# A graph layer's stage between two layers split into four groups, with sums read from PSUM and counts per two units

## The chip, the cores and the metric

The kernel runs on one core of a Trainium2 chip. The engines named here are PE (the matrix engine, with its weight loads as a row of their own), DVE (vector), ACT (scalar), POOL (GpSimd) and SP, whose queue issues the transfers. The metric is the time of one execution on the device in microseconds (us). Before the change three runs took 1261.73, 1264.82 and 1264.86 us, median 1264.82.

## The reference

There are 4096 nodes with 128 features each, `x`, and an adjacency matrix `adj` of 4096 x 4096 bits with about 16 neighbours a row. Two layers follow each other, each behind a normalisation and a rectification:

```python
h = jnp.maximum(_layernorm(x), 0.0)
x = x + masked_max(h, adj)        # per node the maximum of h over its neighbours, 0 if it has none
h = jnp.maximum(_layernorm(x), 0.0)
x = x + gat(h, adj, W, a)         # 4 heads of 32 features
```

and the second layer is

```python
Wh = (h @ W).reshape(N, 4, 32)
e = s_src[:, None, :] + s_dst[None, :, :]          # from Wh and the vector a
e = jnp.where(e >= 0, e, 0.2 * e)
e = jnp.where(adj[:, :, None] > 0, e, -9e15)
h_prime = jnp.einsum('ijh,jhd->ihd', softmax(e, axis=1), Wh)
return elu(h_prime.reshape(N, 128))
```

## The kernel before, in words

All instructions are placed by hand. Each engine has one queue in order, engines wait for each other by semaphores, and a block's end is a barrier of all engines.

**First layer.** A unit is 1024 targets (a group) by 512 sources (a window of four blocks of 128); there are 32 units, `NU`. For each block of 128 sources PE counts, by a matmul with the triangular `rank_w`, the rank of every neighbour in its column of the mask (`code`, line 304, copied by ACT at 248). DVE picks the neighbours of rank 0 and 1 (541), PE fetches their features by a matmul (319), DVE takes the maximum into `acc` (560). What has a higher rank, over the four blocks of a unit, is ranked again (336, 338, 256), picked (549), fetched (350) and its maximum taken (569). What even then is left over is rare: DVE picks it (474), PE fetches it (364), DVE takes the maximum (482), under a branch. The branch hangs on bits: every four units SP copies the last row of the codes (193), DVE reduces them to counts (`count`, 580 to 599) and PE and DVE load the bits (395, 604). The order is written as a loop over `t` (a unit's time) and `s` (eight steps of it). Unit `t`'s near neighbours are at time `t`, the second ranking one or two steps of `t` later, the leftovers `LATE` = 6 later. So the loop runs on after the last unit: this is the tail.

**Stage between the layers.** A block of its own: PE transposes `acc` (697), DVE adds it to `xs`, takes mean and variance (758 to 778), ACT takes the root (814) and normalises (822; DVE does one half at 786), PE transposes back (718), ACT rectifies into `h2t`, PE multiplies by `W` (732), DVE and ACT copy the result into `wh` (746). DVE and POOL reduce the maxima for a flag that chooses the form of the second layer.

**Second layer, `factored_attention`.** A preparation makes from `wh` the weighted values in three f16 pieces and two more for the negative slope (`vals`), with POOL for one product (933), and the source's rows `s` by PE and ACT (958, 982), stored and read back by SP, behind the masks. Then come 8 sweeps (4 groups of 1024 targets, 2 pairs of heads each). In a sweep, for each of 32 blocks of sources, ACT makes steps (1161), DVE makes from them and the mask the matrix `hmat` (1204 where both heads come from ACT, 1207 and 1210 in a mixed block), and PE adds for each of 8 target blocks three matmuls into a bank (1138 twice, 1141). `hmat` has 4 buffers, the steps have 3. After a sweep the 8 banks are copied to SBUF, half by ACT and half by DVE (1103), and DVE adds up the pieces in ten operations spread over the next sweep (`add_up`), with the exponential on ACT (1172, 1174) and the output (1260, 1262) in every second sweep:

```python
if c == 1:
    clear(s - 1)
if 4 <= c < 4 + 2 * PARTS and c % 2 == 0:
    add_up(s - 1, (c - 4) // 2)
if c == 28 and s % NP == 0:
    output(s // NP - 1)
```

## Time and profile before

| | |
|---|---|
| median of three runs | 1264.82 us |
| the profiled run | 1261.12 us, span 1259.5 us |
| PE busy | 1132.3 us, 90% of the span |
| DVE busy | 1128.9 us, 90% |
| ACT busy | 873.0 us, 69% |
| POOL busy | 66.1 us, 5% |
| mean granted clock of PE | 0.964 |

The profile records one execution. Busy time is that of the datapaths; branches and waits are not in it. The clock is the share of PE's full clock of 2.4 GHz that was granted; 0.5 is its lower level of 1.2 GHz. In a timeline a bracket tells the idle time of that engine ahead of the row, and what ended it. Times in the timelines count from the start of the span.

### The profile page before, as it was taken

What the parts mean: (1) busy time and instruction counts of PE and PEld (TensorE: products, weight loads), DVE (VectorE), ACT (ScalarE), POOL (GpSimd) and SP (SyncE); (2) the same over time, 40 slices, a digit from 0 to 9 for tenths busy, and PEclk for the clock granted to TensorE, in tenths of its full rate; (3) what the DMA queues carried; (4) which work ended last, traced back from release to release, by engine and by line L of the source; (5) the groups of instructions that cost most, each with busy time, mean ns of one, the idle gap of its engine ahead of it and who ended that gap; (6) DMA issues with size and microseconds to landing.
All of it is one profiled execution on the core that took longest, in us unless ns stands there. A gap on an engine that the chain in (4) does not pass through costs nothing. (4 is left out here: it accounts for less than half of the span.)

```text
span 1259.5 us, 24935 instructions
## 1 busy us (share of the span) xinstructions
PE 1132.3 (90%) x9291; PEld 731.7 (58%) x9291; DVE 1128.9 (90%) x1443; ACT 873.0 (69%) x1142; POOL 66.1 (5%) x59
## 2 busy tenths in 40 slices
PE   3999999999999999899997372999999998999993
PEld 0344444444344444344443142999998998999893
DVE  6999999999899999799996478899999999999996
ACT  4766666656466566366631055999999999999993
POOL 3930000000000000000000004000000000000000
PEclk9999999999999999999999677899999999999997
DMA  8655455454355454445300025013403321250000
GB/s 279 220 171 183 136 169 171 148 163 139 122 181 179 140 170 143 140 135 168 102 35 2 2 90 232 17 35 135 169 2 113 141 102 40 104 202 12 18 2 18
DMA packets 36998, 148.90 MB, mean 118 GB/s; under 512 B 6645, under 2 KB 11381, under 8 KB 30709
## 3 DMA queue, kind: packets, MB, share of 16 engines
q1 hardware_dynamic: 36856, 147.02, 34.3%
q8 instruction: 88, 1.44, 0.5%
q14 instruction: 54, 0.43, 0.1%
HBM read 111.22 MB, written 35.72 MB: 117 GB/s over the span
## 5 line engine op out<-in xcount | busy, mean ns | idle before, releaser
L1138 PE MATMUL psum<-vals,hmat 128*128 128x165 f16 x4096 | 431.3, 237 | 41.1 <-DVE hmat L1204 26.2
L1141 PE MATMUL psum<-vals,mask 128*128 128x132 f16 x2048 | 423.0, 222 | 0.0
L1138 PEld LDWEIGHTS psum<-vals,hmat 128*128 128x128 f16 x4096 | 317.4, 97 | 52.0 <-DVE hmat L1204 30.2
L560 DVE TENSOR_TENSOR acc<-psum,acc 128x1024 f32<-128x1024 f32 x256 | 313.1, 1223 | 25.9 <-PE psum L319 14.4
L319 PE MATMUL psum<-pick,hparts 128*128 128x512 f16 x1024 | 267.1, 384 | 0.0
L350 PE MATMUL psum<-rest_pick,hparts 128*128 128x512 f16 x1024 | 251.4, 379 | 4.1 <-DVE acc L569 4.1
L248 ACT CAST code<-psum 128x512 f16<-128x512 f32 x256 | 150.0, 586 | 142.4 <-PE psum L304 142.2
L256 ACT CAST rest_code<-psum 128x512 f16<-128x512 f32 x256 | 151.5, 592 | 123.5 <-PE psum L338 123.4
L1161 ACT ACTIVATE step<-wh,dbig 128x1024 bf16<-128x1024 f32 x200 | 210.6, 1140 | 8.6 <-DVE hmat L1210 8.6
L1161 ACT ACTIVATE step<-srow,dbig 128x1024 bf16<-128x1024 f32 x200 | 210.3, 1138 | 9.0 <-PEq L943 5.8
L1141 PEld LDWEIGHTS psum<-vals,mask 128*128 128x128 f16 x2048 | 203.6, 99 | 0.0
L1204 DVE TENSOR_TENSOR hmat<-step,mask 128x2048 f16<-128x2048 bf16 x144 | 174.8, 1218 | 19.8 <-ACT step L1161 17.5
L319 PEld LDWEIGHTS psum<-pick,hparts 128*128 128x128 f16 x1024 | 100.6, 99 | 124.0 <-issue 8.5
L350 PEld LDWEIGHTS psum<-rest_pick,hparts 128*128 128x128 f16 x1024 | 99.6, 98 | 120.3 <-issue 6.0
L238 ACT CAST mask_t<-adjs 128x1024 f16<-128x1024 int32 x128 | 133.7, 1048 | 0.0
L304 PE MATMUL psum<-mask_t,rank_w 128*128 128x512 f16 x256 | 99.4, 388 | 21.3 <-ACT mask_t L238 13.9
L338 PE MATMUL psum<-rest,rank_rest 128*128 128x512 f16 x256 | 97.4, 380 | 0.0
L569 DVE TENSOR_TENSOR acc<-psum,acc 128x1024 f32<-128x1024 f32 x64 | 78.0, 1219 | 7.2 <-PE psum L350 5.6
L541 DVE TENSOR_SCALAR pick<-code 128x2048 f16<-128x2048 f16 x128 | 84.4, 701 | 0.0
L549 DVE TENSOR_SCALAR rest_pick<-rest_code 128x4096 f16<-128x4096 f16 x64 | 78.7, 1229 | 0.5 <-ACT rest_code L256 0.5
L1210 DVE TENSOR_TENSOR hmat<-step,mask 128x1024 f16<-128x1024 bf16 x112 | 76.6, 684 | 0.9 <-ACT step L1161 0.9
L336 PE MATMUL psum<-rest,count_rest 128*128 128x512 f16 x192 | 73.0, 380 | 1.9 <-ACT rest_code L256 1.7
(142 smaller groups left out, 714.9 us busy)
## 6 DMA issues: line engine op xcount, KB each, us to landing
adjs<-in_adj_t SPq DMA_DIRECT2D x128, 512.0 KB, 3.9
mask_t_dram<-mask_t SPq DMA_DIRECT2D x32, 1024.0 KB, 6.6
mask<-mask_t_dram SPq DMA_DIRECT2D x16, 2048.0 KB, 7.2
srow<-s_dram SPq DMA_DIRECT2D x4, 1024.0 KB, 5.3
wh<-s_dram SPq DMA_DIRECT2D x4, 1024.0 KB, 10.5
out_x<-wh SPq DMA_DIRECT2D x4, 512.0 KB, 3.2
last_row<-rest_code SPq DMA_DIRECT2D x64, 1.0 KB, 2.1
xs<-in_x SPq DMA_DIRECT2D x1, 256.0 KB, 3.0
```

What stands on the lines that cost most here:

```text
L238: nc.scalar.copy(mask_t[u % 2][:, q, :], adjs[q][:]).then_inc(mask_ready, 1)
L248: nc.scalar.copy(code[half][:, q, s * GW:(s + 1) * GW], code_ps).then_inc(code_ready, 1)
L256: nc.scalar.copy(rest_code[u % RING][:, k // 4, k % 4, :], rest_code_ps).then_inc(rest_code_ready, 1)
L304: nc.tensor.matmul(code_ps, rank_w[:], mask_t[u % 2][:, q, s * GW:(s + 1) * GW], start=True, stop=True).then_inc(coded, 1)
L319: last = nc.tensor.matmul(near_ps[s % 2][:, side * GW:(side + 1) * GW], hparts[:, WIN * window(u) + q, k, :], pick[half][r][:, q % 2, side ...
L338: nc.tensor.matmul(rest_code_ps, rank_rest[:], part(q), start=(q == 0), stop=True, skip_group_check=True).then_inc(rest_coded, 1)
L350: last = nc.tensor.matmul(rest_ps[:, side * GW:(side + 1) * GW], hparts[:, WIN * window(u) + q, k, :], rest_pick[r][:, side, q, :], start= ...
L560: nc.vector.tensor_tensor(acc_of(u), near_ps[s % 2], acc_of(u), ALU.max).then_inc(maxed, 1)
L1138: nc.tensor.matmul(banks[b][:, k * CH:(k + 1) * CH], m[:, k, b * P:(b + 1) * P], vals[:, c, 2 * a + k, :], start=(c == 0 and k == 0), stop ...
L1141: last = nc.tensor.matmul(banks[b][:, 2 * CH:CO], mask[:, c, b * P:(b + 1) * P], vals[:, c, 2 * a:2 * a + 2, CB:CH], start=False, stop=(c ...
L1161: nc.scalar.activation(step[n % NSB][:, k, :], srow[a][:, k, :], ACT.Relu, bias=dbig[:, c, 2 * a + k:2 * a + k + 1], scale=BIG).then_inc(s ...
L1204: nc.vector.tensor_tensor(m[:], st[:], mask[:, c, :].unsqueeze(1).to_broadcast([P, 2, IW]), ALU.min).then_inc(hmat_ready, 1)
```

## The change

1. **Stage between the layers.** Its block is gone. Its work is issued inside the first layer's loop, per group of 1024 targets: `turn` (transpose, sum, statistics), `normal` (normalisation and transpose back) and `values` (the product with `W`, its copies, and the source rows, which are now stored to memory group by group from here). `middle` places them for groups 0 to 2 at the steps `n = 8 * (t - NU) + s` given in `TURN`, `NORMAL` and `VALUES`, in the loop's tail. Group 3 follows behind the loop.
2. **Counts** are taken per two units (`UB`), so that a unit's leftovers come four units' time behind it instead of six (`LATE`); the ring of codes has five slots instead of seven. The tiles for `adj` lie in `wh`.
3. **Sums from PSUM.** The copies of the banks are gone. DVE takes the sums out of PSUM in two halves of four banks (`take`), right after the sweep; four more operations follow in the next sweep. The weight of the negative slope is negated, and `positive` makes its negative back for the third matmul, which now adds into the columns that the first two have written. At the ends of a sweep PE goes by halves of the targets over two blocks of sources. The exponential and the output are earlier in the sweep and apart. The count of mixed blocks goes from 14 to 15 of 32.
4. **Preparation.** The source rows (958, 982, their store) are gone from it.

The diff, cut to its core and moved to the left:

```diff
-    RING = 7
-    LATE = 6
-    HB8 = 8
+    RING = 5
+    LATE = 4
+    UB = 2
+    HB8 = 2 * UB
...
+TURN, NORMAL, VALUES = {4: 0, 10: 1, 12: 2}, {11: 0, 15: 1, 19: 2}, {13: 0, 17: 1, 21: 2}
+WEIGHTS, SOURCES, SQUARES = 0, 2, 13
+LASTG = NIG - 1
...
+def middle(t, s, turn, normal, values):
+    n = 8 * (t - NU) + s
+    if n in TURN:
+        turn(TURN[n])
+    if n in VALUES:
+        values(VALUES[n])
+    if n in NORMAL:
+        normal(NORMAL[n])
...
+WH_BANKS = (7, 4, 5)
...
+        for gr in range(NIG):
+            sp.wait_ge(s_sb, 2 * (gr + 1))
+            sp.dma_start(s_dram[:, gr * IW:(gr + 1) * IW], s_rows[:, gr % 2, :]).then_inc(s_out[gr % 2], 16)
         for i in range(2):
             sp.wait_ge(mask_out[i], 16 * (NU // 2))
+            sp.wait_ge(s_out[i], 16 * (NIG // 2))
...
+    def root(gr):
+        r = slice(gr * G8, (gr + 1) * G8)
+        act.wait_ge(var2_ready, 2 * gr + 1)
+        nc.scalar.activation(rstd[:, r], rstd[:, r], ACT.Sqrt).then_inc(sqrt2_done, 1)
+    def normal(gr):
+        act.wait_ge(var2_ready, 2 * gr + 2)
+        if gr >= 2:
+            act.wait_ge(h2t_ps, 2 * (gr - 1))
+        mine = range(1 if gr == LASTG else 2)
+        for k in mine:
+            for b in range(GB * k, GB * (k + 1)):
+                c = gr * G8 + b
+                last = nc.scalar.activation(h2[:, gr % 2, b, :], xs[:, c, :], ACT.Relu,
+                                            bias=mean_rstd[:, c:c + 1], scale=rstd[:, c:c + 1])
+            last.then_inc(h2_by_act, 1)
+        for k in mine:
+            g = 2 * gr + k
+            act.wait_ge(h2t_ps, g + 1)
+            nc.scalar.activation(h2t[:, g * GW:(g + 1) * GW], banks[2 + k], ACT.Relu).then_inc(h2t_by_act, 1)
...
+    def values(gr):
+        for n in range(PAIRS * gr + 1, PAIRS * (gr + 1), 2):
+            act.wait_ge(wh_ps, n + 1)
+            copy_wh(nc.scalar.copy, n).then_inc(wh_by_act, 1)
+        if gr >= 2:
+            act.wait_ge(s_out[gr % 2], 16 * (gr // 2))
+        for k in range(2):
+            act.wait_ge(s_ps, 2 * gr + k + 1)
+            nc.scalar.copy(s_rows[:, gr % 2, k * GW:(k + 1) * GW], banks[2 + k][0:H, :]).then_inc(s_sb, 1)
...
+    def turn(gr):
+        if gr == 0:
+            pe.wait_ge(maxed, 8 * NU)
+            pe.wait_ge(rest_maxed, 2 * (NU - NWIN))
+            pe.wait_ge(slot_free, NU - NWIN)
+        if gr == LASTG:
+            pe.wait_ge(rest_maxed, 2 * NU)
+            pe.wait_ge(slot_free, NU)
+        for k in range(2):
+            g = 2 * gr + k
+            if gr > 0:
+                pe.wait_ge(x1_done, g - 1)
+            for j in range(GB):
+                b = GB * g + j
+                last = nc.tensor.transpose(banks[k][:, j * P:(j + 1) * P], acc[:, b * P:(b + 1) * P], ident[:])
+            last.then_inc(x1_ps, 1)
...
+    def normal(gr):
+        if gr == 0:
+            pe.wait_ge(wt_sb, 1)
+            pe.wait_ge(wa_sb, 1)
+        for k in range(2):
+            g = 2 * gr + k
+            if g < NG - 1:
+                pe.wait_ge(h2_by_act, g + 1)
+            else:
+                pe.wait_ge(h2_by_vec, 1)
+            if gr > 0:
+                pe.wait_ge(s_sb, g - 1)
+            for j in range(GB):
+                last = nc.tensor.transpose(banks[2 + k][:, j * P:(j + 1) * P], h2[:, gr % 2, GB * k + j, :],
+                                           ident[:])
+            last.then_inc(h2t_ps, 1)
...
+    def values(gr):
+        if gr == 0:
+            pe.wait_ge(rest_code_ready, 8 * NU)
+            pe.wait_ge(rest_maxed, 2 * NU)
+        for n in range(PAIRS * gr, PAIRS * (gr + 1)):
+            turned(n // 2)
+            before = n - 3
+            if before >= 0:
+                if before % 2 == 0:
+                    pe.wait_ge(wh_by_vec, before // 2 + 1)
+                else:
+                    pe.wait_ge(wh_by_act, before // 2 + 1)
+            for k in range(2):
+                c = 2 * n + k
+                last = nc.tensor.matmul(banks[WH_BANKS[n % 3]][:, k * E:(k + 1) * E], h2t[:, c * P:(c + 1) * P],
+                                        w_ext[:], start=True, stop=True)
+            last.then_inc(wh_ps, 1)
+        for k in range(2):
+            g = 2 * gr + k
+            nc.tensor.matmul(banks[2 + k][0:H, :], w_ext[:, F:F + H], h2t[:, g * GW:(g + 1) * GW],
+                             start=True, stop=True).then_inc(s_ps, 1)
...
             if j == 3:
                 fetch_more(t - LATE, half)
+            if 8 * (t - NU) + s == WEIGHTS:
+                pe.wait_ge(ident_built, 1)
+                pe.wait_ge(w_in, 16)
+                pe.wait_ge(maxed, 8 * NU)
+                nc.tensor.transpose(banks[3][:, 0:P], w_ext[:, 0:F], ident[:]).then_inc(wt_ps, 1)
+            if 8 * (t - NU) + s == SOURCES:
+                pe.wait_ge(wt_sb, 1)
+                pe.wait_ge(a_in, 16 * 2 * H)
+                nc.tensor.matmul(banks[2][:, 0:2 * H], wt[:], a_diag[:], start=True, stop=True).then_inc(wa_ps, 1)
+            middle(t, s, turn, normal, values)
+    turn(LASTG)
+    normal(LASTG)
+    values(LASTG)
...
+    def turn(gr):
+        blocks = range(gr * G8, (gr + 1) * G8)
+        r = slice(gr * G8, (gr + 1) * G8)
+        for g in range(2 * gr, 2 * gr + 2):
+            vec.wait_ge(x1_ps, g + 1)
+            view = xs[:, GB * g:GB * (g + 1), :]
+            nc.vector.scalar_tensor_tensor(view, banks[g % 2].rearrange("p (b f) -> p b f", f=F),
+                                           1.0 / SCALE, view, ALU.mult, ALU.add).then_inc(x1_done, 1)
+        for b in blocks:
+            vec.wait_ge(x1_done, b // GB + 1)
+            nc.vector.bn_stats(stats[:, b, :], xs[:, b, :]).then_inc(stats_ready, 1)
+        for b in blocks:
+            vec.wait_ge(stats_ready, b + 1)
+            last = nc.vector.bn_aggr(mv[:, b, :], stats[:, b, :])
+        link2(last)
+        nc.vector.tensor_scalar(rstd[:, r], mv[:, r, 1], EPS, None, ALU.add).then_inc(var2_ready, 1)
+        link2(nc.vector.tensor_scalar(vareps[:, r], mv[:, r, 1], EPS, -0.5, ALU.add, ALU.mult))
+        vec.wait_ge(sqrt2_done, gr + 1)
+        link2(nc.vector.reciprocal(rstd[:, r], rstd[:, r]))
+        link2(nc.vector.tensor_tensor(vareps[:, r], vareps[:, r], rstd[:, r], ALU.mult))
+        link2(nc.vector.tensor_tensor(vareps[:, r], vareps[:, r], rstd[:, r], ALU.mult))
+        link2(nc.vector.scalar_tensor_tensor(rstd[:, r], vareps[:, r], 1.5, rstd[:, r], ALU.add, ALU.mult))
+        nc.vector.scalar_tensor_tensor(mean_rstd[:, r], mv[:, r, 0], -1.0, rstd[:, r], ALU.mult, ALU.mult
...
+    def normal(gr):
+        if gr < LASTG:
+            return
+        g = 2 * gr + 1
+        vec.wait_ge(h2t_ps, 2 * (gr - 1))
+        for b in range(GB, 2 * GB):
+            c = gr * G8 + b
+            last = nc.vector.tensor_scalar(h2[:, gr % 2, b, :], xs[:, c, :], mv[:, c, 0:1], rstd[:, c:c + 1],
+                                           ALU.subtract, ALU.mult)
+        last.then_inc(h2_by_vec, 1)
+        vec.wait_ge(h2t_ps, g + 1)
+        nc.vector.tensor_scalar(h2t[:, g * GW:(g + 1) * GW], banks[3], 0.0, None, ALU.max).then_inc(h2t_by_vec, 1)
...
+    def values(gr):
+        for n in range(PAIRS * gr, PAIRS * (gr + 1), 2):
+            vec.wait_ge(wh_ps, n + 1)
+            copy_wh(nc.vector.tensor_copy, n).then_inc(wh_by_vec, 1)
...
+            middle(t, s, turn, normal, values)
+    turn(LASTG)
+    normal(LASTG)
+    values(LASTG)
...
-MIXED = 14
+MIXED = 15
...
+HALF = GB // 2
+TAKEN = 6
+PARTS = 2 * TAKEN + 4
...
+        def block_sums(s, c, b):
+            a, m = s % NP, hmat[(NC * s + c) % NHB]
+            for k in range(2):
+                nc.tensor.matmul(banks[b][:, k * CH:(k + 1) * CH], m[:, k, b * P:(b + 1) * P],
+                                 vals[:, c, 2 * a + k, :], start=(c == 0 and k == 0), stop=(c == NC - 1),
+                                 skip_group_check=True)
+            last = nc.tensor.matmul(sums_ps[:, b, :, CB:CH], mask[:, c, b * P:(b + 1) * P],
+                                    plus[a][:, c], start=False, stop=(c == NC - 1), skip_group_check=True)
+            if c == NC - 1:
+                last.then_inc(swept, 1)
+            elif b == GB - 1:
+                last.then_inc(hmat_free, 1)
+        def by_halves(s, c):
+            for half in range(2):
+                for k in range(2):
+                    if half == 0:
+                        pe.wait_ge(hmat_ready, made(s, c + k))
+                    if c == 0 and k == 0 and s > 0:
+                        pe.wait_ge(summed, PARTS * (s - 1) + TAKEN * (half + 1))
+                    for b in range(half * HALF, (half + 1) * HALF):
+                        block_sums(s, c + k, b)
         for s in range(NSW):
-            a = s % NP
-            for c in range(NC):
+            if s < NP:
+                pe.wait_ge(plus_ready, s + 1)
+            by_halves(s, 0)
+            for c in range(2, NC - 2):
...
+                    block_sums(s, c, b)
+            by_halves(s, NC - 2)
...
-                if c == 2 and s > 0:
-                    clear(s - 1)
-                if c == 24 and s % NP == 0 and s > 0:
+                if c == 16 and s % NP == 0 and s > 0:
                     negative_exp(s // NP - 1)
...
+        def positive(a):
+            nc.vector.tensor_scalar(plus[a], vals[:, :, 2 * a:2 * a + 2, CB:CH], -1.0, None, ALU.mult
+                                    ).then_inc(plus_ready, 1)
+        def take(s, half):
+            a, r = s % NP, slice(half * HALF, (half + 1) * HALF)
+            before = PARTS * s + TAKEN * half
+            vec.wait_ge(swept, GB * s + HALF * (half + 1))
+            if before > 0:
+                vec.wait_ge(summed, before)
+            for k in range(2):
+                typical = mean[:, 2 * a + k, :].unsqueeze(1).to_broadcast([P, HALF, C1])
+                nc.vector.scalar_tensor_tensor(bsum[:, r, k, :], sums_ps[:, r, k, 2 * C1:CB], 1.0 / THIRD, typical,
+                                               ALU.mult, ALU.add).then_inc(summed, 1)
+            nc.vector.tensor_copy(low[:, r], sums_ps[:, r, :, CB + C1:CH]).then_inc(summed, 1)
+            vec.wait_ge(summed, before + 2)
+            nc.vector.tensor_tensor(bsum[:, r], bsum[:, r], sums_ps[:, r, :, C1:2 * C1], ALU.add).then_inc(summed, 1)
+            vec.wait_ge(summed, before + 3)
+            nc.vector.tensor_tensor(low[:, r], low[:, r], sums_ps[:, r, :, CB:CB + C1], ALU.add).then_inc(summed, 1)
+            vec.wait_ge(summed, before + 4)
+            nc.vector.tensor_tensor(bsum[:, r], bsum[:, r], sums_ps[:, r, :, 0:C1], ALU.add).then_inc(summed, 1)
 
         def add_up(s, n):
...
             vec.wait_ge(elu_ready, g + 1)
...
+        positive(0)
         for s in range(NSW):
             for c in range(NC):
                 make(s, c)
+                if s == 0 and c == 8:
+                    positive(1)
                 if s > 0:
                     if c == 1:
-                        clear(s - 1)
-                    if 4 <= c < 4 + 2 * PARTS and c % 2 == 0:
-                        add_up(s - 1, (c - 4) // 2)
-                    if c == 28 and s % NP == 0:
+                        take(s - 1, 0)
+                        take(s - 1, 1)
+                    if 6 <= c < 14 and c % 2 == 0:
+                        add_up(s - 1, (c - 6) // 2)
+                    if c == 20 and s % NP == 0:
+                        elu(s // NP - 1)
+                    if c == 23 and s % NP == 0:
```

## Rows read from the trace of the kernel before

**Rows 1.** busy time by stretch: us, PE, PEld, DVE, ACT, POOL, PEclk, DMA, GB/s

```profile
670.80:747.34 76.54, 40.35 (x209) 25.20 (x207) 39.92 (x146) 14.92 (x36) 0.42 (x1) 0.77 0.01 2
747.34:786.80 39.46, 16.89 (x80) 8.78 (x80) 31.95 (x36) 21.43 (x28) 13.46 (x10) 0.72 0.63 252
842.90:1239.50 396.60, 379.25 (x5379) 368.43 (x5376) 382.17 (x425) 380.79 (x380) 0.00 (x0) 0.99 0.22 83
```

**Rows 2.** the same view: a plain unit, two with counts, one with a leftover

```profile
346.37:365.12 18.75, 18.75 (x87) 8.23 (x86) 17.94 (x18) 12.27 (x21) 0.00 (x0) 1.00 0.51 169
365.12:402.91 37.79, 37.79 (x173) 16.44 (x172) 36.69 (x45) 24.73 (x41) 0.00 (x0) 1.00 0.52 169
593.99:614.73 20.74, 20.73 (x95) 9.02 (x94) 19.14 (x20) 12.36 (x21) 0.00 (x0) 1.00 0.47 151
```

**Rows 3.** timeline of DVE, end of the units and tail: start us, us, row

```profile
669.59 1.22 DVE L560 TENSOR_TENSOR acc<-psum,acc 128x1024 f32<-128x1024 f32 x1 [0.93 <-PE psum L319]
...
682.10 1.22 DVE L569 TENSOR_TENSOR acc<-psum,acc 128x1024 f32<-128x1024 f32 x1 [2.76 <-PE psum L350]
...
698.16 0.69 DVE L474 TENSOR_SCALAR over_pick<-rest_code 128x2048 f16<-128x2048 f16 x1 [6.43 <-issue]
...
706.99 0.69 DVE L474 TENSOR_SCALAR over_pick<-rest_code 128x2048 f16<-128x2048 f16 x1 [3.64 <-issue]
```

**Rows 4.** timelines of DVE, ACT and PE in the stage between the layers

```profile
713.76 1.29 DVE L758 SCALAR_TENSOR_TENSOR xs<-psum,xs 128x512 f32<-128x512 f32 x2 [1.58 <-PE psum L697]
...
720.44 0.17 DVE L769 TENSOR_SCALAR rstd<-mv 128x16 f32<-128x16 f32 x1
...
721.98 0.68 DVE L758 SCALAR_TENSOR_TENSOR xs<-psum,xs 128x512 f32<-128x512 f32 x1
...
722.10 3.19 ACT L822 ACTIVATE h<-xs,mean_rstd,rstd 128x128 f32<-128x128 f32 x8 [1.18 <-DVE mean_rstd L778]
...
713.09 1.94 PE L697 MATMUL psum<-ident,acc 128*128 128x128 f32 x16 [1.75 <-PEq L173]
...
726.06 1.97 PE L718 MATMUL psum<-ident,h 128*128 128x128 f32 x8 [7.44 <-DVE xs L758]
...
738.46 4.80 PE L732 MATMUL psum<-w_ext,acc 128*128 128x136 f32 x40
```

**Rows 5.** timelines of POOL and DVE in the preparation

```profile
757.45 1.90 POOL L933 TENSOR_TENSOR part<-wh,dexp 128x1024 f32<-128x1024 f32 x1 [9.74 <-issue]
...
758.64 3.01 DVE L1039 TENSOR_TENSOR part<-part,vals 128x1056 f32<-128x1056 f32 x2 [4.13 <-ACT vals L986]
...
786.81 1.23 DVE L1204 TENSOR_TENSOR hmat<-step,mask 128x2048 f16<-128x2048 bf16 x1 [2.81 <-ACT step L1161]
```

**Rows 6.** timelines of DVE and ACT in a sweep

```profile
901.24 1.22 DVE L1204 TENSOR_TENSOR hmat<-step,mask 128x2048 f16<-128x2048 bf16 x1
902.38 1.28 DVE L1207 SCALAR_TENSOR_TENSOR hmat<-srow,ndcol,mask 128x1024 f16<-128x1024 f32 x1
903.57 0.69 DVE L1210 TENSOR_TENSOR hmat<-step,mask 128x1024 f16<-128x1024 bf16 x1
904.17 0.43 DVE L1231 SCALAR_TENSOR_TENSOR bsum<-acc 128x264 f32<-128x264 f32 x1
...
899.74 13.62 ACT L1161 ACTIVATE step<-srow,dbig 128x1024 bf16<-128x1024 f32 x13
```

**Rows 7.** busy time by stretch, inside a sweep

```profile
870.00:886.00 16.00, 16.00 (x237) 15.93 (x235) 16.00 (x20) 15.75 (x16) 0.00 (x0) 1.00 0.42 153
```

**Rows 8.** the chain that ended last, first steps of three sweeps on ACT

```profile
891.76 3.90 ACT step L1161 x4
...
950.62 5.23 ACT step L1161 x5
...
1005.93 3.90 ACT step L1161 x4
```

**Rows 9.** groups of instructions in the sweeps: DVE's copies of banks

```profile
L1103 DVE COPY acc<-psum 128x462 f32<-128x462 f32 x32 | 18.2, 630 | 2.0 <-PE psum L1141 2.0
```

384 lines of the change are left out of this document (112 added, 272 removed).

## The prediction

> **What bounds the kernel now.** I read the busy time by stage first [rows 1]. The run has four parts. Up to 670.8 us the first layer's units keep PE at its peak: a unit of 1024 targets by 512 sources takes 18.75 us and PE is busy all of it [rows 2]. From 670.8 to 747.3 us (the tail of the first layer and the stage between the layers, 76.5 us) PE is busy 40 us, DVE 40, ACT 15: nobody is full, engines wait for each other. From 747.3 to 786.8 us the second layer is prepared, with DVE as the busiest. From there eight sweeps run, in which PE, DVE and ACT are all over 95% busy; the last matmul is at 1239.5 and 20 us of closing work follow.
>
> **1. The first layer's units.** Counts are taken per two units instead of four: 8 blocks more, each with nine small DVE operations, a load of bits on two engines and a row exchange. Two units with such a block take 37.79 us against 2 x 18.75 = 37.50 without: +0.3 a block, 8 x 0.3 = +2.4 us [rows 2]. The number of small DMAs for the last rows stays (4 per two units for 8 per four); SP's queue has them between the same loads. Bounds 0 (they fall in DVE's gaps) and +5 (0.6 each). With the delay of four units instead of six, the leftover of unit 27, which ran in the tail, comes into the units, where one costs 20.74 - 18.75 = 2.0 us [rows 2]. Sum +4.4: the last unit ends at about 675.2.
>
> **2. The tail and the stage between.** I count from the end of the last unit (before: 670.8, the end of the row at 669.59 [rows 3]). Before, three rounds of "PE gathers 16 matmuls 3.6, DVE takes the maximum 1.2" (one of them ends at 682.1) last to +20; the bits are known at +21; eight halves of units 28 to 31 pass to +42, of which two have a leftover. DVE's idle time of 6.43 us ahead of the first leftover's pick at 698.16 is the load of the bits and four halves of branches, so 1.3 us a half with 1.2 for the load; from that pick to the next at 706.99 are four halves in 8.8 us, so a leftover adds 8.8 - 4 x 1.3 = 3.6. Then 34 us of the middle stage to 747.3 [rows 1, 3].
> The edit takes units 28 and 29 (4 x 1.3 = 5.2 us) in among the rounds; both leftovers seem to belong to units 30 and 31 (5th and 8th half), and stay. Into the rounds come groups 0 to 2 of the middle. A group costs, from [rows 4]: PE 8 transposes 1.0 (16 took 1.94 at the high level of the clock, 8 took 1.97 at the low one); DVE's turn half of the 6.7 us from 713.76 to 720.44, which did twice as many rows, and the small chain 721.98 - 720.44 = 1.5 with its root on ACT, together 5.0; ACT 8 normalisations 3.2, and about 1.4 until the transposes and two rectifications behind them are through, 4.6; PE 16 value matmuls 1.9 (40 took 4.8, double that at the low level) and two source rows at about 0.9 each, copies behind them, 4 to 7.4.
> Every queue is in order, and that is what I walk. Maximum of unit 30 ends +7.4; DVE then runs turn 0 to +12.4 in front of the pick for unit 31, so the last round starts 2.4 us late (maximum at +14.8 instead of +12.5). PE puts turn 1's transposes between the parts of the last gather: DVE turn 1 from +17.7 to +22.7. ACT has normal 0 queued behind root 1, so it starts only at +22 and ends +26.5; PE's turn 2 stands behind normal 0's transposes, so DVE's turn 2 is +26.4 to +31.4. PE's fourth pair of values 0 waits for DVE's first copy, queued behind turn 2: ACT ends values 0 at +35.4. From there groups 1 and 2 are a chain ACT-PE-ACT with nothing beside them: 4.6 + 4 each, to about +52. Behind it stand the branches and the leftovers of 30 (one beside group 1) and 31: +59. Group 3 then runs alone, half of its rows on DVE: 1 + 5.3 + 1.7 + 1.3 + 3 = 12 to the last copy at +71, and its two source rows, their copy and their store (1.7 + 0.6 + 2.5, an allowance) end the block at +76. That is with PE at 2.4 GHz. Before, PE's granted clock fell to the 1.2 GHz level in part of this stretch, after its idle times (mean 0.77, [rows 1]); the values and source rows of three groups at that level add 3 to 4 us each, up to +87. I take +82: against 76.5, +5.5 us. **Ends:** everything hidden: +21 + 5 + 6.5 for the tail, 17 for group 3 = +49.5, -27. Nothing hidden: three groups of 18 us more, 106, +30.
>
> **3. Preparation.** Eight source-row matmuls and their eight ACT copies leave; DVE waited 4.13 us for ACT behind them [rows 5]. That wait goes. Next late is POOL, whose first product starts at 757.45, 10 us after the stage's start [rows 5], and its result gates DVE's fourth operation; so -4, between 0 and -8. The first rows for the sweep are no longer behind a store and are there in time. The new negation of 4224 elements on DVE (f16; 2048 such took 0.69 [rows 3], so 1.4) fits into the 2.8 us in which DVE waited for ACT's first steps [rows 5]. The second one stands in sweep 0, in DVE's slack. If it went at a quarter of that speed it would cost 3.
>
> **4. The sweeps.** In 16 us PE loads 235 weights without a gap, 24 to a block of sources, so 1.635 us a block and 52.3 for 32 [rows 7]. ACT: 13 steps in 13.62, 1.047 each [rows 6]. DVE: 1.14 for a block that ACT makes whole, 1.19 + 0.60 for a mixed one (the starts in [rows 6]). Before, 50 steps and 4 copies of a bank make ACT 54.3, and 56.4 with the two exponential passes of every second sweep; DVE 45.5 + 2.2 (copies) + 5.7 (sums) = 53.4, or 55.7. The steps' starts show 950.62 - 891.76 = 58.86 and 1005.93 - 950.62 = 55.31, pair 114.2 [rows 8].
> After: ACT 49 steps and no copies, 51.3 or 53.4. DVE 17 x 1.14 + 15 x 1.79 = 46.2, sums straight from PSUM twice 1.9, four sums 2.0 = 52.1, or 54.4. A take is six operations of 132 and 264 elements, of which 264 took 0.43 [rows 6]: 0.2 + 0.2 + 3 x 0.35 + 0.43. PE 52.3 and the turn of the sweep: PE ends the first half; DVE takes it in 1.9 beside PE's second half (1.6); PE idles 0.4; PE's first half of the new sweep (1.6) covers the second take but for 0.3. So 0.7, and 0.15 for the next block: odd sweeps 53.3. In even ones ACT's passes at block 16 leave DVE without a step (0.8) and the two output operations (1.14 each, now three blocks apart) cost PE about 1.5: 55.5. Pair 108.8, -5.3; three pairs and the last sweep -17. Ends: -25 (DVE's lower load all gained) and -5 (waits as before, only the copies' time gained).
> At this place the row for a copy out of PSUM counts: 462 elements in 0.63 [rows 9], where 264 in 0.43 and 1024 in 1.28 (0.00112 per element between them) give 0.65 for 462 out of SBUF. So PSUM costs nothing more here. The Trainium skill, VectorE: DVE Perf Modes, section on the TRN2 errata, gives a source in PSUM 120 cycles ahead of the elements and one in SBUF 58; by that the 12 operations would cost 0.8 us more a sweep and the gain would be some 6 us smaller. The trace does not bear it out.
>
> **5. The end.** Second take to +2.3 after the last matmul, four sums 2.5: +4.8; before, twelve operations to 8.2. Passes, output and store stay. -3 (between -2 and -4).
>
> **Sum.** The profiled run took 1261.1 (span 1259.5 and 1.6 around it): + 2.4 + 2.0 + 5.5 - 4 - 17 - 3 = 1247. The three runs were 1261.7 to 1264.9, median 3.7 above the profiled one; I add 2 for that: **1249**.
>
> **Rivals.** (a) The three groups hide as the code's place says: -27 instead of +5.5, 1217; a half of it 1233. For: DVE and ACT idle half of the stretch. Against: the in-order waits above. 0.14. (b) Slower: in the tail the groups run one after another at the 1.2 GHz level, 18 us each: 1249 + 24.5 = 1273. It decides from a stretch of 96 us on, where +19.5 eats the rest. For: PE's clock did fall there. Against: PE is at work until about +28. 0.10. (c) Slower as well: the third matmul of a target block now adds into two runs of 66 columns that the two before have just written. Each 10 ns more is 2.6 us a sweep, 20 in all; 15 ns give 1280, 7 ns undo the gain. Against: count and rank matmuls of the first layer add into one bank back to back. 0.07. The Trainium skill, PSUM — Partial Sum Buffer, Specifications (TRN2), says that non-contiguous patterns slow matmuls significantly; the heads' matmuls here, contiguous, show nothing of it either way. (d) The boundaries and the branches eat the sweeps' gain, no difference: 0.06.
> My forecast has 0.63, its own range 1238 to 1260. A difference under 0.3% (4 us) can't be told from none. Faster takes the forecast and (a): 0.77; same 0.08; slower 0.15. Range 1232 to 1266.
>
> **What would show it.** The first matmul of sweep 0 comes some 6 us later than 788; sweeps of 53.3 and 55.5 us; PE idle under 1 us at each turn; the tail's DVE rows in the order above with ACT's normalisations late; no DVE wait for ACT at the start of the preparation. Wrong if sweep 0 starts before 775 or after 805, or if three matmuls of a target block take over 0.21 us.

## The result, and the profile after

Five runs of the changed kernel took 1254.28 to 1257.94 us, median 1255.32, beside 1261.73 to 1264.92 us, median 1264.82, of the kernel before on the same chip. The ratio is 0.9936, with a 95% interval of 0.9919 to 0.9952: 9.5 us faster by the medians. The profiled executions are 1254.28 us (span 1252.7) and 1261.12 us (span 1259.5), 6.8 us apart. The forecast was 1249, range 1232 to 1266. The sign and the range held; by the medians the gain was 9.5 us where 1249 would have been 15.8, so some four tenths of it are missing, and one step misses more than that.

The first view is the busy time by stretch, with the columns of [rows 1] (us; PE, PEld, DVE, ACT, POOL busy; PEclk; DMA share; GB/s). The stretches are: end of the last unit to start of the preparation; preparation to the first matmul of sweep 0; sweep 2 (with closing work of a group); sweep 3 (without).

```profile
673.30:755.10 81.80, 49.73 (x217) 28.59 (x215) 38.62 (x150) 24.60 (x59) 0.42 (x1) 0.81 0.01 2
755.10:792.87 37.77, 9.04 (x64) 8.88 (x65) 34.21 (x38) 18.52 (x21) 13.35 (x10) 0.65 0.67 275
...
902.40:959.72 57.32, 53.47 (x769) 51.95 (x769) 54.46 (x66) 53.08 (x52) 0.00 (x0) 1.00 0.22 79
959.72:1014.14 54.42, 54.02 (x768) 53.85 (x769) 52.77 (x64) 51.38 (x50) 0.00 (x0) 0.97 0.31 119
```

The account closes from it: the last unit ends 2.5 us later (673.3 for 670.8), tail and middle stage take 5.3 more (81.8 for 76.5), the preparation 3.0 less, so the first matmul of sweep 0 is at 792.87 instead of 788.1. From there to the last matmul the sweeps take 442.8 us instead of 451.2 (8.5 less), and from the last matmul (its start, 1235.65) to the end are 17.05 us instead of 20.2 (3.1 less): 2.5 + 5.3 - 3.0 - 8.5 - 3.1 = -6.8, the difference of the spans.

In the sweeps no engine is full by this view. In sweep 3 ACT is busy 51.4 us of 54.4, and its missing 3 us are what the prediction did not have. The timelines at the turn from sweep 2 to sweep 3 show them (start us, us, engine line operation, idle time before and what ended it); DVE first, then ACT, then PE.

```profile
954.66 1.22 DVE L1243 TENSOR_TENSOR hmat<-step,mask 128x2048 f16<-128x2048 bf16 x1
956.59 1.23 DVE L1243 TENSOR_TENSOR hmat<-step,mask 128x2048 f16<-128x2048 bf16 x1 [0.71 <-ACT step L1209]
957.73 0.49 DVE L1265 SCALAR_TENSOR_TENSOR bsum<-psum,mean 128x132 f32<-128x132 f32 x2
...
959.15 0.42 DVE L1273 TENSOR_TENSOR bsum<-bsum,psum 128x264 f32<-128x264 f32 x1
959.68 0.50 DVE L1265 SCALAR_TENSOR_TENSOR bsum<-psum,mean 128x132 f32<-128x132 f32 x2
...
961.45 1.28 DVE L1246 SCALAR_TENSOR_TENSOR hmat<-wh,ndcol,mask 128x1024 f16<-128x1024 f32 x1
962.64 0.68 DVE L1249 TENSOR_TENSOR hmat<-step,mask 128x1024 f16<-128x1024 bf16 x1
...
952.23 8.41 ACT L1209 ACTIVATE step<-wh,dbig 128x1024 bf16<-128x1024 f32 x8
963.36 7.39 ACT L1209 ACTIVATE step<-wh,dbig 128x1024 bf16<-128x1024 f32 x7 [2.72 <-DVE hmat L1249]
...
957.35 0.22 PE L1169 MATMUL psum<-acc,mask 128*128 128x132 f16 x1
959.72 0.31 PE L1166 MATMUL psum<-vals,hmat 128*128 128x165 f16 x2 [2.15 <-DVE bsum L1273]
```

DVE makes blocks 0 and 1 of the new sweep, then both takes in one piece, 957.73 to 961.45, 3.7 us. ACT's eight steps end at 960.64; with them its three step buffers (blocks 2, 3 and 4) are full, and it stands for 2.72 us until DVE has made block 2. The rows close a loop: DVE had waited 0.71 us for ACT's step of block 1, behind that block it does the takes and block 2, and ACT's next step waits for block 2. PE had finished at about 957.4 and waits for the first take: 2.3 us. The waits of ACT in the sweeps (total us, times, longest), of the kernel before and of this one, say how often:

```profile
ACT step L1161 <- DVE hmat L1210: 11.9, 31, 1.5
```

```profile
ACT step L1209 <- DVE hmat L1249: 23.8, 17, 3.1
```

Before, ACT waited 31 times, 1.5 us at the longest; its own copies of banks lay in the time in which DVE copied. Of the 17 waits now, seven are at the turns, of about three microseconds each.

### The profile page after: what moved, and what is told of

Its sections match the earlier page's. It is cut to its first block and busy times, and to the rows that moved or that the text cites. A ratio compares the mean times of both kernels' runs of the same rounds, so it can differ in the third digit from the quotient of the medians.

```text
span 1252.7 us, 25069 instructions
## 1 busy us (share of the span) xinstructions
PE 1128.5 (90%) x9291; PEld 733.1 (59%) x9291; DVE 1124.3 (90%) x1535; ACT 855.3 (68%) x1117; POOL 65.9 (5%) x59
## 5 line engine op out<-in xcount | busy, mean ns | idle before, releaser
L1166 PE MATMUL psum<-vals,hmat 128*128 128x165 f16 x4096 | 424.7, 237 | 44.5 <-DVE hmat L1243 30.6
L1166 PEld LDWEIGHTS psum<-vals,hmat 128*128 128x128 f16 x4096 | 315.8, 97 | 51.3 <-issue 40.3
L1209 ACT ACTIVATE step<-srow,dbig 128x1024 bf16<-128x1024 f32 x196 | 206.1, 1135 | 17.8 <-DVE hmat L1249 11.6
L1209 ACT ACTIVATE step<-wh,dbig 128x1024 bf16<-128x1024 f32 x196 | 205.3, 1136 | 12.2 <-DVE hmat L1249 12.2
L1169 PE MATMUL psum<-plus,mask 128*128 128x132 f16 x1024 | 210.1, 221 | 0.0
L1169 PE MATMUL psum<-acc,mask 128*128 128x132 f16 x1024 | 209.8, 220 | 0.0
L1243 DVE TENSOR_TENSOR hmat<-step,mask 128x2048 f16<-128x2048 bf16 x136 | 165.3, 1220 | 15.9 <-ACT step L1209 12.4
L286 ACT CAST mask_t<-wh 128x1024 f16<-128x1024 int32 x128 | 133.6, 1048 | 0.0
L393 PE MATMUL psum<-mask_t,rank_w 128*128 128x512 f16 x256 | 99.4, 388 | 21.4 <-ACT mask_t L286 14.1
L1169 PEld LDWEIGHTS psum<-plus,mask 128*128 128x128 f16 x1024 | 102.5, 100 | 0.0
L1169 PEld LDWEIGHTS psum<-acc,mask 128*128 128x128 f16 x1024 | 102.0, 100 | 0.0
L1249 DVE TENSOR_TENSOR hmat<-step,mask 128x1024 f16<-128x1024 bf16 x120 | 82.3, 686 | 1.5 <-ACT step L1209 1.5
```

The lines of the kernel that those rows point to most:

```text
L286: nc.scalar.copy(mask_t[u % 2][:, q, :], adjs[q]).then_inc(mask_ready, 1)
L393: nc.tensor.matmul(code_ps, rank_w[:], mask_t[u % 2][:, q, s * GW:(s + 1) * GW], start=True, stop=True).then_inc(coded, 1)
L1166: nc.tensor.matmul(banks[b][:, k * CH:(k + 1) * CH], m[:, k, b * P:(b + 1) * P], vals[:, c, 2 * a + k, :], start=(c == 0 and k == 0), stop ...
L1169: last = nc.tensor.matmul(sums_ps[:, b, :, CB:CH], mask[:, c, b * P:(b + 1) * P], plus[a][:, c], start=False, stop=(c == NC - 1), skip_gro ...
L1209: nc.scalar.activation(step[n % NSB][:, k, :], srow[a][:, k, :], ACT.Relu, bias=dbig[:, c, 2 * a + k:2 * a + k + 1], scale=BIG).then_inc(s ...
L1243: nc.vector.tensor_tensor(m[:], st[:], mask[:, c, :].unsqueeze(1).to_broadcast([P, 2, IW]), ALU.min).then_inc(hmat_ready, 1)
```

## The experiments

Each ran beside the kernel before on the same chip; differences to the changed kernel are taken from the ratios, of 1263 us. An interval is about 2 us to either side, so a difference of 2 us between two of the changed kernels can't be told from none by the times alone; where the text goes further it does so by the traces. In this section a turn is the change from one sweep to the next, its idle time is counted from the start of PE's last matmul of the old sweep to that of the first of the new one, and the numbers for blocks 0 and 1 and for blocks 2 to 29 are what PE took there above 1.634 us a block. The changed kernel has: idle 0.73, 2.07, 2.37, 0.62, 2.37, 1.68, 2.37 us at its seven turns (the 2.37 behind each sweep with closing work); 0.40 in blocks 0 and 1 (1.6 in sweep 3, for the clock, see below); 2.33 in blocks 2 to 29 of a sweep with closing work and nothing in the others.

**Taking early** (half 0 behind block 0, half 1 behind block 1).

```
-    if c == 1:
-        take(s - 1, 0)
-        take(s - 1, 1)
+    if c < 2:
+        take(s - 1, c)
```

> Theory L (DVE's lead): at the turn of a sweep PE waits because DVE comes to the take about 2 us after PE has ended the first half; the take's own length (1.85 us a half) is as predicted. Here DVE takes the first half behind source block 0 of the new sweep and the second half behind block 1, so the first take starts up to 1.9 us earlier, but PE's first half then waits for block 1, made between the two. I expect PE's idle time around a turn (now 2.4 + 0.4 us after the sweeps with closing work, 1.7 to 2.1 + 0.4 after the others) to fall by about 1 us, seven times: 7 us less than the changed kernel, 1248. Rival T (the take's length): the take starts as soon as PE's half is there and lasts 1.85 us, so nothing is gained, and the second take now stands behind block 1, + 1.1 us each: 1255 to 1263.

Measured: 1252.82 us, ratio 0.9922 [0.9905, 0.9938], 1.8 us less than the changed kernel. The idle time at the turn is 0.62 us at all seven, but blocks 0 and 1 cost 1.34 instead of 0.40. So PE's wait at the turn is for the take, and the take came late; but of the 7.9 us less of idle time at the seven turns some 6 came back in blocks 0 and 1. Between the two theories.

**14 shared blocks instead of 15.**

```
-    MIXED = 15
+    MIXED = 14
```

> One source block fewer of 32 has its first half made by DVE: DVE 0.65 us less per sweep, ACT 1.05 us more (ACT 52.4 or 54.4 of a sweep of 54.3 or 57.3). Theory L (DVE sets the length of a sweep): 0.5 us less for each of eight sweeps, 4 us less, 1251. Rival A (ACT's steps set it, DVE waits for them): 1 us more each, 1263. Rival T (only the take's length counts): no change, 1255.

Measured: 1257.54 us, ratio 0.9954 [0.9937, 0.9971], 2.3 us more. None of the three numbers came. By the traces ACT now has 50 steps of 1.046 and stands exactly 2.72 us once in each sweep: 52.3 + 2.7 = 55.0, and the sweeps without closing work take 54.87 (54.3 to 54.7 in the changed kernel): there one more step for ACT makes the sweep longer.

**Three of the four sums cut to an eighth** (work left out).

```
-    ins = nc.vector.tensor_tensor(bsum[:], bsum[:], low[:], ALU.add)
+    ins = nc.vector.tensor_tensor(bsum[:, 0:1], bsum[:, 0:1], low[:, 0:1], ALU.add)
...
```

> Leaves work out: three of the four sums behind each take act on one block of targets of eight, so its output is not the reference's. It takes 1.8 us of DVE work away in source blocks 6 to 12 of seven sweeps, far from the turn and behind four buffers of lead. Theory L: DVE has no lead at the turn because its work fills the sweep, so the 1.8 us come back at the next turn or in the blocks where PE waits: 1.5 us a sweep, 10 us less, 1245 (and 1.5 less at the end of the run). Rival T: a turn costs the take's length whatever DVE did before; only the end of the run gains, 1253.

Measured: 1252.87 us, ratio 0.9919 [0.9902, 0.9935], 2.1 us less. Theory L in this form falls: DVE had 1.8 us less in each of seven sweeps and the sweeps kept nearly their length. Turns behind closing work stayed at 2.37 us, and ACT still stood 2.72 us or more behind the takes. The small gain is the end of the run and 0.5 us in each sweep with closing work.

**All four groups behind the tail.**

```
-    TURN, NORMAL, VALUES = {4: 0, 10: 1, 12: 2}, {11: 0, 15: 1, 19: 2}, {13: 0, 17: 1, 21: 2}
+    TURN, NORMAL, VALUES = {}, {}, {}
...
-    turn(LASTG)
-    normal(LASTG)
-    values(LASTG)
+    for gr in range(NIG):
+        turn(gr)
+        normal(gr)
+        values(gr)
```

> All four groups of the stage between the layers run behind the tail of the first layer, one after another, instead of three of them inside it. Prediction step 2 had for that case 106 us from the last unit's end to the preparation, against 81.8 measured: 24 us more, 1279. Rival H (the groups hide almost nothing where they are, since the chain ACT-PE-ACT of groups 1 and 2 runs alone anyway): under 10 us more, 1265.

Measured: 1274.21 us, ratio 1.0082 [1.0060, 1.0104], 18.4 us more than the changed kernel and slower than before. DVE's timeline: the end of the last round and the starts of the four groups, then the preparation.

```profile
674.08 1.22 DVE L728 TENSOR_TENSOR acc<-psum,acc 128x1024 f32<-128x1024 f32 x1 [0.75 <-PE psum L409]
...
711.93 1.29 DVE L814 SCALAR_TENSOR_TENSOR xs<-psum,xs 128x512 f32<-128x512 f32 x2 [0.62 <-PE psum L501]
...
726.85 1.29 DVE L814 SCALAR_TENSOR_TENSOR xs<-psum,xs 128x512 f32<-128x512 f32 x2 [2.42 <-PE psum L501]
...
756.76 1.29 DVE L814 SCALAR_TENSOR_TENSOR xs<-psum,xs 128x512 f32<-128x512 f32 x2 [3.08 <-PE psum L501]
...
773.87 0.29 DVE L1058 TENSOR_TENSOR bexp<-wh,gmax 128x128 f32<-128x128 f32 x1 [1.92 <-PEq L217]
```

From the last unit (675.3) to the preparation are 98.6 us, 16.8 more than the 81.8 of the changed kernel, where the prediction's end for "nothing hidden" was 106. A group alone takes 14.3 to 15.6 us, so of 45 us of three groups the tail hides 17, and 28 lie open. That is why groups put inside a tail that is 50% idle still made this stretch longer than it was before, when all four groups' work took 34 us in a block of its own [rows 1, 3]: four groups one by one are some 60.

**Group 0's normalisation ahead of group 1's root.**

```
-    ..., {11: 0, 15: 1, 19: 2}, ...
+    ..., {9: 0, 15: 1, 19: 2}, ...
```

> Group 0's normalisation stands ahead of group 1's root and turn instead of behind them. Prediction step 2 said that the in-order queues make the three groups late: ACT has group 0's normalisation (at 698.5, 13.3 us idle ahead of it) queued behind group 1's root. If that order is what costs, the normalisation runs from about 687, and turn 2 and the first values come some 5 us earlier: sweeps start 3 to 6 us earlier, 1251. Rival: group 3 and the leftovers of the last unit set the end of the stage whatever group 0 does: 1255, no change; or later by the transposes that PE now holds ahead of its last gather, 1258.

Measured: 1257.30 us, ratio 0.9952 [0.9936, 0.9969], 2.0 us more, which is within the intervals of no change. ACT's timeline, and DVE's start of the preparation:

```profile
688.02 3.19 ACT L332 ACTIVATE h<-xs,mean_rstd,rstd 128x128 f32<-128x128 f32 x8 [1.14 <-DVE mean_rstd L828]
...
757.29 0.29 DVE L1055 TENSOR_TENSOR bexp<-wh,gmax 128x128 f32<-128x128 f32 x1 [1.94 <-PEq L217]
```

The normalisation ran 10 us earlier (688.0 for 698.5), and the stage took 82.2 us from the last unit (675.1) instead of 81.8. The wait that the prediction described is there, and removing it gives nothing: PE then holds group 0's transposes ahead of its last gather, and the last round ends 1 us later against the unit's end. The chain of groups 1 and 2 behind it starts at the same place (716.85 against 715.71, with the unit's end 1.8 us later).

**The shared blocks placed otherwise.** With 15 of 32 the changed kernel has BBmBmB...mBBmBm..., B made whole by ACT, m shared.

```
-    mixed_to = [c * MIXED // NC for c in range(NC + 1)]
+    mixed_to = [(c * MIXED + 8) // NC for c in range(NC + 1)]
```

> With three sums shortened the turns after the sweeps with closing work kept their 2.37 us of idle PE, so DVE's amount of work is not what makes it late there. New theory S (ACT's steps around the turn): source blocks 0 and 1 of a sweep are both made whole by ACT, four steps in a row (BBmBm..., with a second pair BB at blocks 15 and 16, just where ACT has the two exponential passes); DVE makes block 1 only when the fourth step has ended and comes to the take only then. Here the same 15 blocks are shared, but placed as BmBm..., with the pairs BB at blocks 8, 9 and 23, 24. Theory S: one step of ACT (1.05 us) fewer ahead of the take: the idle time at a turn 2.37 to about 1.3, some 1 us for each of seven turns, 7 us less than the changed kernel, 1248. Rival L (DVE's work ahead of the take): DVE has 0.65 us more to make ahead of the take, so 0.6 us more a turn: 1259.

Measured: 1250.78 us, ratio 0.9895 [0.9879, 0.9912], 5.2 us less than the changed kernel. The gain is near that of theory S, but not where it said. Behind closing work the idle time fell only from 2.37 to 2.24; the gain is in blocks 2 to 29 of those sweeps (2.33 to 1.14, no pair BB beside the exponential passes now) and in the other turns (1.27). ACT at this turn:

```profile
952.44 8.41 ACT L1209 ACTIVATE step<-wh,dbig 128x1024 bf16<-128x1024 f32 x8
962.77 1.15 ACT L1209 ACTIVATE step<-wh,dbig 128x1024 bf16<-128x1024 f32 x1 [1.92 <-DVE hmat L1243]
964.57 3.23 ACT L1209 ACTIVATE step<-wh,dbig 128x1024 bf16<-128x1024 f32 x3 [0.65 <-DVE hmat L1249]
```

**16 shared blocks.**

```
-    MIXED = 15
+    MIXED = 16
```

> Every second block is shared (BmBm...): ACT 48 steps instead of 49 a sweep, DVE 0.65 us more (53.3, or 55.1 with closing work). Theory S: as in the run with 15 blocks placed otherwise at the turn, and ACT 1.05 us less in every sweep, most of it in the sweeps with closing work: 1246. Rival L (DVE is the bound): 0.65 us more each, 1260.

Measured: 1254.31 us, ratio 0.9920 [0.9900, 0.9939], 2.0 us less than the changed kernel. Sweeps without closing work 53.57, with it 56.73 us: a little less for ACT helps the one, a little more for DVE hurts the other. Neither theory's number.

**Blocks mBmB..., taking early.** The two edits together, with 24 in place of 8.

> Blocks placed as mBmB... (pairs BB at 8, 9 and 24, 25), and the first half taken behind block 0 and the second behind block 1. Theory S: with the early take alone PE idled 0.62 us at each turn and 1.34 us inside the first two blocks, waiting for block 1. ACT's steps for block 1 now end one step earlier, so 0.9 of the 1.34 goes: 7 x 0.9 = 6 us less than with the early take alone, 1246. Rival L: no less than with the early take alone, 1252, since DVE makes block 0 in 1.8 us instead of 1.2 ahead of the first take.

Measured: 1251.87 us, ratio 0.9904 [0.9887, 0.9920], 2.3 us less than with the early take alone. Blocks 0 and 1 still cost 1.34 us at every turn, so theory S misses its place again: what PE waits for there is the second take, not the step of block 1.

**Both DVE's work and ACT's step taken away** (the placed blocks, with the sums cut; work left out).

> Leaves the same work out as the run with short sums (three of four sums on one block of targets), in the kernel with the blocks placed BmBm at the turn. Theory J (two chains, ACT's steps and DVE's makes, come to the turn together, so that each hides the other): the pattern alone left 2.24 us of idle PE after the sweeps with closing work, now with DVE busy without a gap up to the take, and short sums alone left 2.37, with ACT busy without a gap. Both together: 1.8 us of DVE's work gone with ACT a step earlier: the idle time to about 0.8, and less inside the blocks: 2 us for each of seven sweeps against the pattern alone (1250.8): 1238. Rival T (a floor of the take and of the order of PE's halves): about 2 us idle stays at these turns; only 1 to 2 us from the end of the run: 1249.

Measured: 1250.06 us, ratio 0.9892 [0.9874, 0.9910], 0.4 us less than the placed blocks alone, which can't be told from nothing. PE's waits in the sweeps, with the placed blocks and with both:

```profile
PE psum L1166 <- DVE bsum L1273: 9.3, 7, 2.0
```

```profile
PE psum L1166 <- DVE bsum L1273: 9.1, 7, 2.0
```

Theory J falls as well: 1.8 us of DVE's work in blocks 6 to 12 changes seven waits by 0.2 us in all. It did show where the lead goes. In the sweeps with closing work ACT's two passes bring DVE's lead over PE (from the end of making a block to PE's start on it) down to 0.1 us at block 17, whether it was 0.9 us at block 16 (placed blocks) or 1.6 (with the sums cut as well); it is 0.1 again at block 24, behind the output operations, and eight blocks are left to regain it.

**Sums on POOL** (placed blocks; three of four sums moved).

```
+    @block.gpsimd
+    def _(pool):
+        for s in range(NSW - 1):
+            for n in (0, 1, 3):
+                add_part(nc.gpsimd, pool, s, n)
...
-    if 6 <= c < 14 and c % 2 == 0:
-        add_up(s - 1, (c - 6) // 2)
+    if c == 8:
+        add_up(s - 1, 2)
```

> The kernel with the blocks placed BmBm at the turn, and three of the four sums behind each take but the last are done by POOL, which has nothing to do in the sweeps; DVE keeps the reciprocal. All work is done. DVE loses 2.1 us a sweep. Theory J with POOL beside DVE at no cost: as with short sums, 1240. Rival P (DVE and POOL hinder each other: POOL's sums of 528 elements take some 1.3 us each as its operations on 512 do, and DVE's operations beside them get longer by as much): nothing gained, 1251 to 1256.

Measured: 1262.41 us, ratio 0.9991 [0.9981, 1.0001]: 12 us worse than the placed blocks, all of the gain gone. Timelines of POOL, DVE and ACT:

```profile
965.46 2.00 POOL L1144 TENSOR_TENSOR low<-low,ratio 128x528 f32<-128x528 f32 x1 [44.68 <-DVE bsum L1298]
967.53 2.16 POOL L1147 TENSOR_TENSOR bsum<-bsum,low 128x528 f32<-128x528 f32 x1
...
966.43 2.10 DVE L1271 SCALAR_TENSOR_TENSOR hmat<-wh,ndcol,mask 128x1024 f16<-128x1024 f32 x1
968.45 1.78 DVE L1274 TENSOR_TENSOR hmat<-step,mask 128x1024 f16<-128x1024 bf16 x1
...
971.29 1.27 DVE L1271 SCALAR_TENSOR_TENSOR hmat<-wh,ndcol,mask 128x1024 f16<-128x1024 f32 x1
972.49 0.68 DVE L1274 TENSOR_TENSOR hmat<-step,mask 128x1024 f16<-128x1024 bf16 x1
...
970.27 10.51 ACT L1228 ACTIVATE step<-wh,dbig 128x1024 bf16<-128x1024 f32 x10 [2.57 <-DVE hmat L1274]
```

The same two DVE operations take 1.27 and 0.68 us alone and 2.10 and 1.78 beside POOL: 1.9 us lost to save 1.4 in these two sums. Rival P, and harder than it said: the sweeps got 1.9 us longer, those without closing work 55.5 for 53.7. The delay lies right behind the takes, where ACT's buffers are full: ACT stands 2.57 us there where it stood 0.65 with the placed blocks alone, and these 1.9 us are the sweep's. The Trainium skill, SBUF — State Buffer, section "Who interferes with whom", has POOL and DVE share a pair of ports under an exclusive lock, which a DVE operation with two inputs in SBUF needs too beside a POOL operation that reads SBUF, so that the second to start waits for the first. The trace agrees: DVE's operation of 968.45 ends at 970.2, some 0.5 us behind POOL's at 969.7, and a free one takes 0.68.

**The new sweeps alone**, in the kernel before.

> The kernel before with the new sweeps alone (sums taken from PSUM, third matmul with negated columns, 15 shared blocks, closing work at 16, 20 and 23); units, tail, middle stage and source rows in the preparation as before. By the traces the sweeps and the end gave 8.5 + 3.1 us and the front cost 2.5 + 5.3 - 3.1: this should be 1264.8 - 11.6 = 1253, some 2 us less than the whole change (1 us of it lost to the negation ahead of the first sweep). Rival (the sweeps' gain depends on the new front, for instance by when the first rows are there): 1257 or more.

Measured: 1252.92 us, ratio 0.9920 [0.9903, 0.9936], 2.0 us less than the whole change. As expected: the reordering of the front (counts, three groups in the tail) brings nothing. Whether it costs something the times don't tell; the whole gain is the sweeps' and the end's.

**A fourth buffer for ACT's steps** (with the placed blocks).

```
-    NSB = 3
+    NSB = 4
...
-    bsum = sb("bsum", [P, GB, 2, C1], F32, scope)
-    low = sb("low", [P, GB, 2, C1], F32, scope)
+    bsum, low = [h2t[:, NC * CD + i * SUMS:NC * CD + (i + 1) * SUMS].rearrange("p (b k e) -> p b k e", b=GB, k=2)
+                 for i in range(2)]
```

> The kernel with the blocks placed BmBm at the turn and a fourth buffer for ACT's steps (the sums behind a take lie in the part of the first layer's accumulator that the negated columns leave free, which makes the room). Theory R (ring of steps): while DVE does both takes in one piece (3.7 us) ACT fills its three buffers and then stands: 2.5 to 3.3 us idle at each turn (3.0 to 4.1 a sweep in the changed kernel), and from there to the next turn it runs without a gap, so that ACT's work plus this idle time is the length of a sweep: 51.3 + 3.0 = 54.3, 53.3 + 4.0 = 57.3; before it was idle 1.1 us. It explains why less work for DVE gave almost nothing. With a fourth buffer ACT makes one more block in that time, 1.6 us less idle at a turn. The gain is cut off where DVE or the turn itself is next: 0.5 us in a sweep without closing work (idle PE at its turn 1.27 to 0.79) and 1.0 in one with it (1.14 us inside the blocks behind the exponential passes): 4.5 us less than with three buffers, 1246. Rival L (DVE's back-to-back work from the closing operations to the take sets the turn, and ACT's idle time is only its slack): under 1 us, 1250 to 1251.

Measured: 1243.87 us, ratio 0.9843 [0.9829, 0.9856]: 6.6 us less than with three buffers, 11.7 less than the changed kernel and 19.8 less than the kernel before. It is the fastest of all. Sweeps 2 and 3 by the busy time, and ACT behind the same turn:

```profile
901.20:955.41 54.21, 52.42 (x768) 52.06 (x768) 54.11 (x66) 52.09 (x52) 0.00 (x0) 1.00 0.25 87
955.41:1008.62 53.21, 52.57 (x768) 52.22 (x768) 52.19 (x64) 52.09 (x51) 0.00 (x0) 1.00 0.32 122
...
948.02 9.45 ACT L1210 ACTIVATE step<-wh,dbig 128x1024 bf16<-128x1024 f32 x9
958.58 11.55 ACT L1210 ACTIVATE step<-wh,dbig 128x1024 bf16<-128x1024 f32 x11 [1.12 <-DVE hmat L1244]
```

ACT stands 1.12 us here instead of 1.92 + 0.65, and 2.09 at the other turns instead of 2.66 + 0.65 or 1.80 + 0.65. Nothing is lost in blocks 2 to 29 of either kind of sweep; the turns take 0.79 and, behind closing work, 1.93. DVE is now busy 54.1 of 54.2 us in the sweep with closing work: there it is at its own bound. Theory R holds, with 2 us more than it had said. Against the placed blocks with three buffers a sweep without closing work is 0.5 us shorter, all of it at the turn. One with closing work is 1.6 us shorter, 0.3 at the turn and 1.3 in blocks 2 to 29: with three buffers DVE came out of ACT's two exponential passes like this,

```profile
930.74 1.23 DVE L1243 TENSOR_TENSOR hmat<-step,mask 128x2048 f16<-128x2048 bf16 x1 [1.37 <-ACT step L1209]
```

and with four it has no wait there and is still 1.4 us ahead of PE at block 17. So the fourth buffer helps at two places, the takes, where DVE does something else, and the passes, where ACT does, and the passes are the larger part: 4.0 of the 6.3 us of three pairs of sweeps. This kernel holds two edits; of the 11.7 us the placing of the blocks had 5.2 by itself. The fourth buffer in the changed kernel's own order of blocks did not run.

## Why the prediction was right in sign and short in size

**Units: +4.4 forecast, +2.5 measured.** The last unit ends at 673.3. In the eleven experiments with the same units it ends between 673.7 and 677.3, most near 675.4, which is +4.6. But the old units end at 673.3 too, in the run of the new sweeps alone, 2.5 us later than in the kernel before:

```profile
672.10 1.22 DVE L560 TENSOR_TENSOR acc<-psum,acc 128x1024 f32<-128x1024 f32 x1 [0.93 <-PE psum L319]
```

So +4.4 is not contradicted, and executions differ by more than half of it; its terms can't be told apart in the trace.

**Tail and middle stage: +5.5 forecast, +5.3 measured** (81.8 us against 82). The rows in the predicted order, DVE first, then ACT:

```profile
680.09 1.22 DVE L735 TENSOR_TENSOR acc<-psum,acc 128x1024 f32<-128x1024 f32 x1 [0.88 <-PE psum L439]
681.23 1.28 DVE L812 SCALAR_TENSOR_TENSOR xs<-psum,xs 128x512 f32<-128x512 f32 x2
...
694.71 1.29 DVE L812 SCALAR_TENSOR_TENSOR xs<-psum,xs 128x512 f32<-128x512 f32 x2 [4.97 <-PE psum L500]
...
700.88 1.23 DVE L735 TENSOR_TENSOR acc<-psum,acc 128x1024 f32<-128x1024 f32 x1 [1.23 <-issue]
...
735.86 0.69 DVE L648 TENSOR_TENSOR acc<-psum,acc 128x512 f32<-128x512 f32 x1 [2.11 <-PE psum L453]
...
755.10 0.29 DVE L1055 TENSOR_TENSOR bexp<-wh,gmax 128x128 f32<-128x128 f32 x1 [1.91 <-PEq L217]
...
698.33 0.21 ACT L322 ACTIVATE rstd<-rstd 128x8 f32<-128x8 f32 x1 [13.29 <-DVE rstd L821]
698.45 3.17 ACT L332 ACTIVATE h<-xs,mean_rstd,rstd 128x128 f32<-128x128 f32 x8
```

Turn 0 ends at +12.9 (forecast +12.4) and the last leftover at +63.2 (forecast +59). One point in between was off: turn 1 of DVE starts at +21.4 instead of +17.7, and the maximum of the last round is behind it. The ten matmuls of the last gather that stand ahead of turn 1's transposes took 4.4 us, at a granted clock of 0.50, the 1.2 GHz level, behind 4.3 us of idle PE. The first ten of another gather took 2.3 us at 1.00, in the run with all groups behind the tail:

```profile
689.39 4.43 PE L439 MATMUL psum<-rest_pick,hparts 128*128 128x512 f16 x10 [4.32 <-DVE acc L735]
```

```profile
678.20 2.32 PE L440 MATMUL psum<-rest_pick,hparts 128*128 128x512 f16 x10 [0.74 <-DVE acc L737]
```

PE's granted clock of the whole stretch is 0.81, for 0.77 before [rows 1]. So rivals (a), all hidden, and (b), all serial, are both out, (b) with its price measured: the groups put one after another made the kernel slower than before, at 14 to 16 us each, not 18. What the prediction gave as a cause of the lateness, group 0's normalisation behind group 1's root, is not one: the run without that order was no faster. The cause is the chain of groups 1 and 2 on ACT and PE, which it also named.

**Preparation: -4 forecast, -3.0 measured.** The wait of 4.13 us for ACT [rows 5] is gone; a new one of 1.26 stands ahead of a later operation, and what DVE waits for there hangs on POOL, as predicted; the negation of 4224 elements is in the gap ahead of the first steps:

```profile
765.31 2.32 POOL L981 TENSOR_TENSOR part<-wh,dexp 128x1024 f32<-128x1024 f32 x1 [9.83 <-issue]
...
769.45 1.79 DVE L1090 TENSOR_TENSOR vals<-part,vals 128x1056 f16<-128x1056 f32 x1 [1.26 <-ACT vals L1030]
...
789.20 1.28 DVE L1253 TENSOR_SCALAR acc<-vals 128x4224 f16<-128x4224 f16 x1 [0.53 <-PEq L991]
```

**Sweeps: -17 forecast, -8.5 measured. This is the step that failed.** Forecast 53.3 and 55.5 us, measured 54.3 and 57.3, for 55.3 and 58.9 by ACT's starts before [rows 8]. Its parts as prices held: a take starts 1.9 us after the one before (957.73, 959.68; forecast 1.9), DVE is busy 52.8 and 54.5 us (forecast 52.1 and 54.4), the copies out of PSUM cost no more than out of SBUF (0.42 for 264 elements). By the figures in the Trainium skill, VectorE: DVE Perf Modes, section on the TRN2 errata, the estimate was 0.8 us more a sweep there; these rows do not show it. The matmul into two runs of 66 columns kept its duration, so rival (c) is out. The groups of that matmul, before and after (busy us, mean ns):

```profile
L1141 PE MATMUL psum<-vals,mask 128*128 128x132 f16 x2048 | 423.0, 222 | 0.0
```

```profile
L1169 PE MATMUL psum<-plus,mask 128*128 128x132 f16 x1024 | 210.1, 221 | 0.0
```

Wrong was the term "the turn of the sweep, PE idle 0.7 and 0.15 for the next block". It took DVE to be ready for the take when PE ends its half, and ACT's 51.3 us to be a load that lies beside the rest. But an engine with as little slack as ACT's can't stand still for free. At each turn DVE takes both halves in one piece of 3.7 us; ACT fills three buffers and stands for some 3 us (3.05 and 4 a sweep with the small waits); then it runs to the next turn with one or two pauses of 0.3 and 0.65. Its work and this idle time make the sweep: 51.2 + 3.0 = 54.3, and 53.6 + 4.1 = 57.7 for sweep 2 by its starts. Before, ACT had 54.3 us of work and 1.1 of idle time in a plain sweep. So of the 3 us of work taken from ACT per sweep two came back as a wait. Such a sum of work and idle time comes out for any engine; that here it is the cause is seen from the loop in the rows at the turn and from the runs below. PE sees it as idle time of 1.7 to 2.4 us at five of seven turns (the prediction named under 1 us as what would show it right), and 0.40 in blocks 0 and 1 for the 0.15 of the forecast. The other term, 2.3 us for the passes and the output in a sweep with closing work (0.8 + 1.5), held in its sum: 2.33 in blocks 2 to 29. Its parts did not: DVE stood 1.9 us for ACT's steps behind the passes, not 0.8.

Four other readings of this fell: DVE has too much work (short sums: 2 us instead of 10), ACT's steps in a row at the turn (right in size, wrong in place), the two together (nothing), DVE relieved by POOL (worse). What speaks for the ring of steps is the fourth buffer: with it the sweeps took 53.2 and 54.2 us. But it gives room at the passes as well as at the takes, so it is no measure of the takes alone: with the placing of the blocks, which is in that kernel too, the 2.3 us of PE's idle time in blocks 2 to 29 are gone, and of ACT's 3 us at the turn 1 to 2 are left. The POOL run says the same from the other side: 1.9 us more of idle ACT at the turn, 1.9 us more a sweep. A plain sweep of 53.2 meets the forecast's 53.3, but in a kernel with two more edits. The forecast had missed the wait because it followed DVE and PE through the turn, and not ACT.

The clock is not a part of it worth naming. Behind one of the turns with 2.4 us of idle PE the first two blocks took 4.88 us instead of 3.67, and the mean granted clock of that stretch was 0.65, between the levels of 1.2 and 2.4 GHz. Stretches 959.72 to 964.60 and 1014.14 to 1017.81:

```profile
959.72:964.60 4.88, 4.88 (x48) 4.88 (x49) 4.88 (x10) 2.16 (x3) 0.00 (x0) 0.65 0.04 13
1014.14:1017.81 3.67, 3.59 (x49) 3.22 (x49) 3.67 (x9) 0.81 (x2) 0.00 (x0) 1.00 0.87 295
```

But that sweep took 54.42 us and sweep 5, without such a dip, 54.27: of the 1.2 us PE got 1.1 back at the next turn, where it idled 0.62 us instead of 1.68, since ACT and DVE had gone on. In the other kernels the dip hits another turn, two, or none.

**End: -3 forecast, -3.1 measured.**

## What to carry to other kernels

When several engines are over 95% busy in a loop, add up for each not only its work but the longest time in which it must stand because a partner does something else in one piece; then take the whole time from the partner's use of the last block ahead of that piece to the next buffer that it frees, and compare it with the work that fills the ring between the two. Here that time is 1.1 us for block 1, 3.7 for the takes and 1.9 for block 2, together 6.7; the ring's three blocks are 4.2 us of ACT's work; ACT stands for the difference, some 2.7 us, once per turn, and 1.8 us less work for DVE elsewhere in the sweep hardly changed it. The ring has to last the other way too, where the producer does something else: ACT's two passes of 2.1 us. Work put into a half idle stretch hides only as far as its own chain from engine to engine allows: here 17 of 45 us.

## What the runs showed of the hardware

- POOL beside DVE: DVE's operations with two inputs in SBUF took 2.10 and 1.78 us instead of 1.27 and 0.68, and POOL's sums of 528 elements 2.0 to 2.2 us, where DVE does them in 0.70.
- DVE's reads of PSUM in the takes cost what reads of SBUF cost: 264 elements in 0.42 us, with 0.43 for the same count out of SBUF [rows 6].
- A matmul that adds into two runs of 66 columns, written just before by two others, costs the same 221 ns as one into a single run of 132 did (222).
